# One wide VectorE operation per slot, one routing operation per step, x2 by halves

## What was changed

The wide operations get new steps and slots: no slot of a step holds more than one, where the two halves of x2 and the two operations that make z count as one. The routing's fifteen operations go from eight steps to fifteen, and stand between `gated` and `s_pre`. x2, its high and its low part are made by halves of 64 tokens, and the gate tiles of a half wait for that half. Four pieces of TensorE's filling work move by a step, and up pieces now go ahead of down pieces. The gate activation waits for the i/g sums only, and the high part of h only for `tanh_done`. The output y is added up and stored three steps later.

```diff
-    3: [("up", 1, 2), ("up", 1, 3), ("up", 2, 0), ("up", 2, 1)],
-    4: [("down", 0, 0), ("down", 0, 1)],
-    5: [("up", 3, 0), ("up", 3, 1)],
-    6: [("down", 1, 0), ("down", 1, 1)],
+    3: [("up", 1, 2), ("up", 1, 3), ("up", 2, 0)],
+    4: [("up", 2, 1), ("down", 0, 0)],
+    5: [("down", 0, 1), ("up", 3, 0)],
+    6: [("up", 3, 1), ("down", 1, 0), ("down", 1, 1)],
...
-ORDER = {"gate": 0, "down": 1, "up": 1, "turn": 2, "router": 3}
-
-UP_END = {0: 0, 1: 3, 2: 3, 3: 5, 4: 8, 5: 9, 6: 11, 7: 12, 8: 13, 9: 15}
-GLU_AT = (1, 4)
-HID_HI_AT, HID_AT = (2, 5), (3, 5)
+ORDER = {"gate": 0, "up": 1, "down": 2, "turn": 3, "router": 4}
+
+UP_END = {0: 0, 1: 3, 2: 4, 3: 6, 4: 8, 5: 9, 6: 11, 7: 12, 8: 13, 9: 15}
+
+GLU_LATE_AT = (1, 4)
+HID_HI_LATE_AT = (2, 5)
+HID_EARLY_AT, HID_LATE_AT = {1: 5}, {0: 3}
 SUM_EARLY_AT = {2: 8, 3: 9, 4: 11, 5: 12, 6: 14, 8: 16, 9: 18}
 SUM_LATE_AT = {1: 7, 7: 15}
-HID_LO_AT = {0: 3, 1: 5, 2: 5, 3: 6, 4: 9, 5: 10, 6: 12, 7: 13, 8: 14, 9: 16}
-X1_AT, X1_SPLIT_AT, LOGITS_AT, POW_AT, ROUTING_AT = -16, -15, -13, -8, -7
-X2_AT = 19
-Z_AFTER, SCAN_INPUTS_AFTER, Y_AFTER = PART, PART + 2, LAG + PART
-BEGIN, END = base(0) + X1_AT, T + Y_AFTER
+HID_LO_EARLY_AT = {0: 4, 1: 6}
+HID_LO_LATE_AT = {2: 6, 3: 8, 4: 9, 5: 10, 6: 12, 7: 13, 8: 14, 9: 16}
+X1_AT, X1_SPLIT_AT, LOGITS_AT, POW_AT, ROUTING_AT = -15, -14, -13, -10, -9
+X2_AT, X2_LOW_AT = 19, (19, 20)
+Z_AFTER, SCAN_INPUTS_AFTER, Y_AFTER = PART, PART + 2, LAG + PART + 3
+BEGIN, END = base(0) + X1_AT, T - PART + Y_AFTER
...
                     if v == X2_AT:
-                        act.wait_ge(x2_ready, c + 1)
                         wait(act, inputs_done, c)
-                        act.activation(x2_p[0][:, :, :], x2T[:, c % 2], ACT.Copy).then_inc(x2_high, 1)
+                        for half in range(2):
+                            toks = slice(PTOK * half, PTOK * (half + 1))
+                            act.wait_ge(x2_ready, 2 * c + half + 1)
+                            act.activation(x2_p[0][:, :, toks], x2T[:, c % 2, :, toks], ACT.Copy).then_inc(x2_high, 1)
                 if 0 <= s < T:
...
-                    act.wait_ge(f_summed, s + 1)
...
                 if u == 0:
                     dve.wait_ge(exp_ready, c + 1)
                     dve.tensor_scalar(exp_plus[:, :], exp_neg[:, :], 1.0, None, ALU.add).then_inc(route, 1)
+                if u == 1:
                     after(1)
                     dve.reciprocal(scores[:, :], exp_plus[:, :]).then_inc(route, 1)
-                if u == 1:
+                if u == 2:
                     after(2)
                     dve.tensor_tensor(biased[:, :], scores[:, :], router_bias[:, :], ALU.add).then_inc(route, 1)
+                if u == 3:
                     after(3)
                     dve.tensor_copy(took_wait[:, :], biased[:, 0:1])
                     dve.max(out=best[:, :], in_=biased[:, :]).then_inc(route, 1)
-                if u == 2:
+                if u == 4:
...
             def glu_hid(c, q, to):
-                if to is hid_p[0]:
-                    dve.wait_ge(glu_half, SHARED * c + q + 1)
-                    hid_free(dve, c, q)
+                dve.wait_ge(glu_half, SHARED * c + q + 1)
+                hid_free(dve, c, q)
                 return dve.scalar_tensor_tensor(out=to[:, (UNITS * c + q) % 3], in0=glu_tmp[:, q, :],
                                                 scalar=0.5 / SCALE ** 2,
                                                 in1=up_ps[q][:, 2:4, :].rearrange("p a n -> p (a n)"),
                                                 op0=ALU.mult, op1=ALU.mult)
+
+            def hid_low(c, q):
+                r = (UNITS * c + q) % 3
+                if q < SHARED:
+                    dve.wait_ge(glu_done, 2 * (SHARED * c + q + 1))
+                else:
+                    dve.wait_ge(gelu_done, E * c + q - SHARED + 1)
+                dve.tensor_tensor(hid_p[1][:, r], hid[:, r], hid_p[0][:, r], ALU.subtract).then_inc(hid_ready, 1)
...
                         dve.wait_ge(router_done, min(c + 3, CHUNKS))
-                        dve.scalar_tensor_tensor(out=x2T[:, c % 2].rearrange("p k n -> p (k n)"),
-                                                 in0=tok_ps[:, D:2 * D], scalar=1.0 / (3.0 * SCALE),
-                                                 in1=x1T[:, c % 3].rearrange("p k n -> p (k n)"),
-                                                 op0=ALU.mult, op1=ALU.add).then_inc(x2_ready, 1)
+                        sums = tok_ps[:, D:2 * D].rearrange("p (k n) -> p k n", k=KD)
+                        for half in range(2):
+                            toks = slice(PTOK * half, PTOK * (half + 1))
+                            dve.scalar_tensor_tensor(out=x2T[:, c % 2, :, toks], in0=sums[:, :, toks],
+                                                     scalar=1.0 / (3.0 * SCALE), in1=x1T[:, c % 3, :, toks],
+                                                     op0=ALU.mult, op1=ALU.add).then_inc(x2_ready, 1)
                     for q in SUM_EARLY_AT:
                         if v == SUM_EARLY_AT[q]:
                             sum_unit(c, q)
-                    if v == HID_HI_AT[1]:
-                        glu_hid(c, 1, hid_p[0])
-
-            def late(s):
-
-                for c, v in live(s):
-                    for q in SUM_LATE_AT:
-                        if v == SUM_LATE_AT[q]:
-                            sum_unit(c, q)
-                    if v == HID_HI_AT[0]:
-                        glu_hid(c, 0, hid_p[0])
-                    for q in range(SHARED):
-                        if v == HID_AT[q]:
-                            glu_hid(c, q, hid).then_inc(glu_done, 1)
-                        if v == GLU_AT[q]:
-                            glu(c, q)
                     if v == X1_AT:
                         dve.wait_ge(x_here[c % 2], 16 * (c // 2 + 1))
                         if c == 0:
@@ -658,17 +665,30 @@
                                           x_in[:, c % 2].rearrange("p k (t b) -> p k t b", b=B),
                                           two_plus_gate[:, :, :].unsqueeze(2).broadcast_to([P, KD, STEPS, B]),
                                           ALU.mult).then_inc(x1_ready, 1)
+                    for q in HID_EARLY_AT:
+                        if v == HID_EARLY_AT[q]:
+                            glu_hid(c, q, hid).then_inc(glu_done, 1)
+                    for q in HID_LO_EARLY_AT:
+                        if v == HID_LO_EARLY_AT[q]:
+                            hid_low(c, q)
+
+            def late(s):
...
+                    for q in SUM_LATE_AT:
+                        if v == SUM_LATE_AT[q]:
+                            sum_unit(c, q)
+                    for q in range(SHARED):
+                        if v == HID_HI_LATE_AT[q]:
+                            glu_hid(c, q, hid_p[0]).then_inc(glu_done, 1)
+                        if v == GLU_LATE_AT[q]:
+                            glu(c, q)
+                    for q in HID_LATE_AT:
+                        if v == HID_LATE_AT[q]:
+                            glu_hid(c, q, hid).then_inc(glu_done, 1)
+                    for q in HID_LO_LATE_AT:
+                        if v == HID_LO_LATE_AT[q]:
+                            hid_low(c, q)
 
             def route_step(s):
...
-                route_step(s)
                 if 0 <= scan < T:
                     dve.wait_ge(s_sig, scan + 1)
                     dve.scalar_tensor_tensor(out=gated[:, :, :], in0=s_gate[:, :, :], scalar=1.0,
                                              in1=z[:, scan // PART % 2, :, scan % PART, :], op0=ALU.add,
                                              op1=ALU.mult).then_inc(s_gated, 1)
+                route_step(s)
+                if 0 <= scan < T:
...
-                    dve.wait_ge(o_act, s + 1)
                     dve.wait_ge(tanh_done, s + 1)
...
-                if half == 0 and n == 0:
-                    if c == 0:
+                if n == 0:
+                    if c == 0 and half == 0:
                         pe.wait_ge(bias_chain, BIAS_STEPS)
                         pe.wait_ge(pick_tok_ready, 1)
                         pe.wait_ge(w_low, split_count("Wx_3"))
-                    pe.wait_ge(x2_low, c + 1)
+                    pe.wait_ge(x2_low, 2 * c + half + 1)
```

More of the change, by code:

```diff
@@ L245, in build @@
         f_summed, ig_summed, o_summed = sem("f_summed"), sem("ig_summed"), sem("o_summed")
-        igf_act, o_act = sem("igf_act"), sem("o_act")
+        igf_act = sem("igf_act")
         parts_done, cell_done, tanh_done = sem("parts_done"), sem("cell_done"), sem("tanh_done")
@@ L259, in build @@
         every = slice(None)
-        SPLITS = [("router", router_p, every, every, routerW[:, 0:KD], SCALE, (w_router, 16), -39)]
+        SPLITS = [("router", router_p, every, every, routerW[:, 0:KD], SCALE, (w_router, 16), BEGIN)]
         for q in range(SHARED):
@@ L382, in _ @@
                             .then_inc(x1_low, 1)
[L383 to L386, removed]
```

(42 more changed lines are left out.)

## The program it belongs to

```python
def cond(v, q, W1, b1, W2, b2):            # v: [8, 512, 256]
    h = silu(q @ W1.T + b1)
    gate = sigmoid(h @ W2.T + b2)[:, None, :]
    ...                                     # Haar analysis, details and mean times gate, synthesis
    return v + a

def moe(x, t_emb, router_W, router_bias, w1, w3, w2, W1e, W2e):
    shared = silu(xf @ w1) * (xf @ w3) @ w2
    s = sigmoid(concat([xf, tf], -1) @ router_W)
    _, topk_idx = top_k(s + router_bias, 2)
    s_sel = take_along_axis(s, topk_idx, 1);  denom = s_sel.sum(1, keepdims=True)
    gates = where(denom > 1e-9, s_sel / (denom + 1e-9), 1 / 2)
    combine = zeros((N, 8)).at[arange(N)[:, None], topk_idx].add(gates)
    y = einsum('enh,ehc->enc', gelu(einsum('nc,ech->enh', xf, W1e)), W2e)
    return (shared + einsum('ne,enc->nc', combine, y)) / 3

def lstm(x, h0, Wx, Wh, b):                 # c0 = 0
    def step(h, c, xw_t):
        A = xw_t + h @ Wh                   # i, f, o, g: 256 columns each
        c = sigmoid(f) * c + sigmoid(i) * tanh(g)
        return sigmoid(o) * tanh(c), c

def leaky(h_t, z, W, b, alpha):
    def step(h, z_t):
        gate = sigmoid(h @ Wh.T + z_t @ Wz.T + b)
        return tanh(h * (1 - alpha) + gate * z_t)

x = x + cond(x, cond_1024, ...)
x = x + moe(x, cond_1024, ...)
x = x + lstm(x, cond_1024, ...)
x = x + leaky(cond_1024, x, ...)
```

## Baseline

| what | value |
|---|---|
| median of 3 runs | 1368.64 us (1364.4 to 1370.61) |
| the profiled execution: its time, its span | 1364.12 us, 1362.2 us |
| granted TensorE clock, mean over the span | 0.968 |
| PE busy | 1266.1 us (93%) |
| PE weight loads busy | 1167.0 us (86%) |
| DVE busy | 1166.8 us (86%) |
| ACT busy | 696.2 us (51%) |
| POOL busy | 365.0 us (27%) |
| chain that ended last | DVE 49%, PE 40%, issue 7%, ACT 2% |

### One profiled run, no edit

One profiled execution on the slowest core, in us unless ns is written; L12 is line 12 of the kernel. 1 busy time (PEld: TensorE's weight loads), 2 busy tenths in 40 slices (PEclk: granted clock), 3 DMA queues, 4 the chain that ended last, 5 costly groups with the idle time before them and its releaser, 6 DMA issues.

```text
span 1362.2 us, 82383 instructions
## 1 busy us (share of the span) xinstructions
PE 1266.1 (93%) x33812; PEld 1167.0 (86%) x33812; DVE 1166.8 (86%) x6800; ACT 696.2 (51%) x3748; POOL 365.0 (27%) x1269
## 2 busy tenths in 40 slices
PE   4799999999999999999999999999999999999974
PEld 3689888888888889988888898889889888889873
DVE  5888888888888888888888888888888888888863
ACT  3545555555555555555555555555555555555543
POOL 3112222222322222222222232222223222222222
PEclk8999999999999999999999999999999999999955
DMA  8000000000000000000000000000000000000000
GB/s 281 6 8 12 12 6 12 12 10 12 12 10 8 12 10 12 12 12 6 11 12 10 12 12 10 8 12 12 10 12 12 9 9 12 6 7 8 7 5 8
DMA packets 34633, 22.67 MB, mean 17 GB/s; under 512 B 19280, under 2 KB 33232, under 8 KB 34256
## 3 DMA queue, kind: packets, MB, share of 16 engines
q1 hardware_dynamic: 33024, 17.31, 4.4%
q10 hardware_dynamic: 1232, 0.10, 0.1%
HBM read 13.20 MB, written 4.19 MB: 13 GB/s over the span
## 4 chain that ended last, share of the span: by engine, by line
DVE 49%; PE 40%; issue 7%; ACT 2%; SPq 1%; DMA 1%; DVEq 0%; POOLq 0%
PE fo_ps L758 11%; DVE gate_sums L685 11%; PE ig_ps L758 10%; PE tok_ps L758 8%; DVE hid_lo L670 7%; DVE moe_sum L591 6%; PE scan_ps L758 6%; PE up_ps L758 5%; DVE h_both L727 4%; DVE parts L702 4%; DVE gated L713 3%; DVE s_pre L718 2%; DVE hid L606 2%; DVE h L729 1%; SPq L299 1%
## 5 line engine op out<-in xcount | busy, mean ns | idle before, releaser
L408 POOL TENSOR_TENSOR s_lo<-s_hist,s_hi 128x16 f16<-128x16 f32 x511 | 114.7, 225 | 891.5 <-ACT s_hist L478 891.5
L758 PE MATMUL fo_ps<-h_both,Wh_lo 128*128 128x8 f16 x4096 | 254.9, 168 | 53.5 <-DVE h_both L727 42.8
L758 PEld LDWEIGHTS fo_ps<-h_both,Wh_lo 128*128 128x128 f16 x4096 | 175.6, 96 | 123.3 <-DVE h_both L727 109.1
L461 ACT ACTIVATE cell_gates<-gate_sums 128x48 f32<-128x48 f32 x512 | 124.4, 243 | 294.6 <-DVE gate_sums L685 290.8
L758 PE MATMUL fo_ps<-h_both,Wh_hi 128*128 128x16 f16 x4096 | 250.6, 169 | 0.7 <-DVE h_both L733 0.4
L685 DVE TENSOR_REDUCE gate_sums<-fo_ps 128x16 f32<-128x32 f32 x1024 | 191.0, 187 | 69.7 <-PE fo_ps L758 63.9
L470 ACT ACTIVATE cell_gates<-gate_sums 128x16 f32<-128x16 f32 x512 | 110.5, 216 | 198.3 <-DVE gate_sums L685 198.3
L758 PE MATMUL up_ps<-x_hi,W1e_hi 128*128 128x128 f16 x1024 | 191.1, 220 | 3.6 <-DVE hid L606 3.6
L758 PE MATMUL up_ps<-x_lo,W1e_hi 128*128 128x128 f16 x1024 | 191.0, 220 | 0.0
L758 PE MATMUL up_ps<-x_hi,W1e_lo 128*128 128x128 f16 x1024 | 191.0, 220 | 0.0
L758 PE MATMUL ig_ps<-h_both,Wh_hi 128*128 128x16 f16 x4096 | 176.5, 169 | 0.0
(11 more groups left out here) (163 smaller groups left out, 4589.7 us busy)
## 6 DMA issues: line engine op xcount, KB each, us to landing
x_in<-x_dram SPq DMA_DIRECT2D x32, 128.0 KB, 2.5
out_dram<-y SPq DMA_DIRECT2D x64, 64.0 KB, 2.0
W1e_sb<-W1e_dram SPq DMA_DIRECT2D x4, 512.0 KB, 8.9
W2e_sb<-W2e_dram SPq DMA_DIRECT2D x4, 512.0 KB, 9.0
w_sb<-w_dram SPq DMA_DIRECT2D x3, 512.0 KB, 7.1
Wx_sb<-Wx_dram SPq DMA_DIRECT2D x1, 1024.0 KB, 8.9
Wh_sb<-Wh_dram SPq DMA_DIRECT2D x1, 1024.0 KB, 10.8
gateW<-L_W_dram SPq DMA_DIRECT2D x2, 256.0 KB, 3.2
```

The source lines that it names most:

```text
L408: pool.tensor_tensor(s_lo[:, (scan + 1) % 2], was, s_hi[:, (scan + 1) % 2], ALU.subtract)\
L461: act.activation(now[:, 0:3 * HB], gate_sums[:, s % 2, 0:3 * HB], ACT.Tanh, scale=0.5 / SCALE)\
L758: return mm(to, w, a, start=start, stop=True, skip_group_check=True)
```

## Expected

It took the TensorE-VectorE-ScalarE loop, lengthened mostly by VectorE's queue, as the bound. Gains of 3.1 us a chunk less 0.5 for TensorE, cut to 2.4, gave 77 us over 32 chunks, about 1 at the ends: 1290 us, range 1270 to 1318.

## Timing with the edit

Run time went down by 6.9%.

The kernel after the change takes 1274.31 us (median) against 1366.52 us of the kernel before, measured side by side: a ratio of 0.9314, 95% interval 0.9275 to 0.9353. About 92 us are gone. One of its four executions took 2435.81 us, for a reason that no run here shows; the ratio leaves it out, and the other three lie between 1271.05 and 1275.62 us.

A forecast was written before the change was run, and what follows sets the result against it.

The forecast's parts named there:

- Three overfull steps: Steady chunk, VectorE's queue: with wide operations spread, three steps of about 3.0 to 3.1 us lose some 0.7 us each, 2.1 a chunk.
- The routing: Small operations moved between `gated` and `s_pre`: five or six routing steps lose 0.1 to 0.27 us, 1.0 us a chunk together.
- TensorE takes over: Steps 0, 4, 5, 6 and 9 of a chunk become TensorE-bound at 2.4 to 2.5 us, taking back 0.5 us.
- The dropped waits: Waits removed before the gate activation and h's high part: long met already, so no gain counted.
- The sum: Whole loop: 3.1 - 0.5 = 2.6 us a chunk at best, 2.4 kept, 77 us over 32 chunks, giving 1290 us.
- The 0.2 us kept back: Per chunk, 2.4 us counted instead of 2.6, because TensorE is already busy for 38.89 of 40.30 us.
- The rival: TensorE's reordered fill waits in its queue for hid and its low part, 0.2 us in most steps: 1380 us; slower 0.03.

## Looking back

### Why the prediction was right, and the step that failed

**The main cause.** The kernel is a loop of 512 dependent steps. VectorE's queue, and in places GpSimd's operations beside it, overfilled some of the steps. The change evened this out until TensorE sets twelve steps of 16 and the loop's own latency the other four: the chain went from DVE 49%, PE 40% to PE 91%, a chunk from 40.30 to 37.17 us, and the whole from 1366.52 to 1274.31 us. Taken apart on the kernel before, the new places of the wide operations alone gave 29 us, the new order of the routing alone 30 us, and h's single wait alone 16 us. That is 75 of 92 us. A further part shows in the kernel after: with x2 whole and y added three steps earlier it is 15 us slower. So placing wide operations, GpSimd's among them, is worth about 45 us, routing 30, the wait 16 to 19.

**Three overfull steps: right, a little too large.** It was forecast that three steps of 3.0 to 3.1 us would lose some 0.7 us each, 2.1 us a chunk. On the mean of many chunks they took 2.78, 2.95 and 3.09 us and lost 0.53, 0.68 and 0.70, 1.9 us. What the forecast did not see is that VectorE's queue was not all of it. In the second of them, VectorE's subtraction hid_lo (128x256) took 0.67 us instead of 0.42 in 30 of 31 chunks and ended 0.28 us after GpSimd's 0.67 us subtraction x_lo. Moving the wide operations of VectorE alone did not cure this: that kernel had the three steps at 2.52, 2.61 and 2.43 us, and now `parts`, 0.19 us long, took 0.49 us beside x_lo and ended 0.05 us after it. Halving x2 split that subtraction in two, in different steps, and the later y left step 2. The forecast counted the halves as one and priced nothing for them; they were worth about 15 us. The Trainium skill, page SBUF — State Buffer, section "SBUF: two separate sides", says that a VectorE operation with two SBUF inputs and a GpSimd operation that reads SBUF take a shared port pair as an exclusive lock for the whole instruction. The trace agrees for GpSimd's wide operations: `parts` has two SBUF inputs and stood until GpSimd ended in 118 cases out of 118, while `glu_tmp`, with one input in PSUM, kept its 0.41 us in 28 out of 28. It does not agree for every GpSimd operation: exp_neg, a power of 128x8 elements with both inputs in SBUF, is on record with 1.64 us, and the 29 `parts` that ran inside it in the kernel after kept their 0.19 us.

**The routing: right.** 1.0 us a chunk was forecast. Steps 8 to 12 lost 1.05 us together and step 15 another 0.1; alone on the kernel before, the new order gave 1.0 us a chunk (40.19 to 39.19) and 30 us in all. The operations now stand in the gap between `gated` and `s_pre`.

**TensorE takes over: right, one step late.** 2.4 to 2.5 us were forecast for the steps whose fill is large. They came as 2.44, 2.39, 2.37, 2.50 and 2.39 us, each in the step behind the fill, since a step's fill delays the next h. Over the old bare step of 2.31 us they cost 0.54 us a chunk, as forecast (0.5). With TensorE's x_lo products left out of the up pieces, the twelve steps it had held at 2.29 to 2.50 us fell to medians between 2.24 and 2.39 us, eight of them to 2.24 or 2.25.

**The dropped waits: the step that failed.** It was said that they "had long been met and give nothing I count". For ScalarE's gate activation that held: it started 0.034 us after the i/g sums with two waits and with one. For h it failed. The semaphore had indeed been raised earlier (ScalarE's operation for it ended 0.11 us before `tanh_c` in the step looked at), but the second wait still cost the loop: from the start of `tanh_c` to h it was 0.30 us with two waits and 0.24 with one, and the bare step went from 2.31 to 2.24 us. Put back into the kernel after, that one wait costs 19 us (1293.2 against 1274.31). The time is that of one more instruction. With two waits VectorE ran an EVENT_SEMAPHORE instruction ahead of every h, 512 in all, and it was this one that waited for the late signal of `tanh_c`; h started 0.066 us after it. With one wait it is not there. The Trainium skill, page Perfetto Trace Analysis, section "Identifying Dependency Chains", says that an instruction which waits on several engines may have EventSemaphore instructions put ahead of it. The trace agrees, though both signals here come from one engine, ScalarE.

**The sum: 16 us too high, and partly right by luck.** The forecast added up 3.1 - 0.5 = 2.6 us a chunk and kept 2.4, because TensorE was already busy for 38.89 of 40.30 us; measured were 3.0. The 0.2 us kept back (6 us in all) had no ground: the chunk takes 37.17 us now, less than that busy time, whose matmuls need about 36.7 us when they follow each other without a wait. The three steps gave 0.2 us less than forecast. And the steps that grew over the kernel before took back only 0.28 us. So the wait of h, 16 to 19 us, has the size of the error, but it is not the only term of it.

**The rival did not come.** It said that TensorE's pieces, ordered anew, wait in its queue for hid, 0.2 us in most steps, and end the gain at 1380 us. Over 28 chunks of the kernel after, the matmuls of the down pieces, which read hid, started late 28 times, once a chunk, and by 0.09 us at most.

### What to carry to other kernels

Where a loop's engines run in fixed order, list each step's operations by slot, and let no slot hold more than the wait it hides behind; one wide operation per slot and small operations inside another's latency gain without removing any work. Place GpSimd's wide operations by the same list: they hold up VectorE's short SBUF operations on the critical path for as long as they run. On the loop's own path drop a wait that a later signal of the same engine implies, even if it is always met: here it cost 0.07 us a step. What to look for in the trace is a semaphore instruction ahead of the operation that carries the late signal. The one that carried an early signal cost nothing. Whether writing h's two waits in the other order would have done as well was not run.

### What the runs showed of the hardware

A VectorE operation of 0.19 us with two SBUF inputs took 0.30 to 0.50 us when a GpSimd operation of 0.45 to 0.67 us was running, and ended 0.04 to 0.05 us after it in 118 cases. One of 0.42 us ended 0.28 us after it. So in both cases the operation took, after GpSimd's end, its own time less 0.14 us.

An operation with two waits ran as two instructions, the first with the wait written last. That took 0.066 us from one start to the next where this wait was the late one (VectorE, h), and nothing where it was met early (ScalarE, gate activation: 0.034 us behind its input either way).

Taking work from TensorE can give part of the time back through its clock. With 2.7 us less work a chunk in the kernel after, 15 us were gained, not 35: the granted clock fell to between 0.54 and 0.65 in fourteen steps of 447, which took 1 us longer each, while the kernel after had one such step and the other kernels one to three.
